# A subspace rotation with two batches of a group on each half of the TensorE array

**Profiler page.** The page is one execution under the profiler, slowest core; times in us unless marked ns, Lnnn a source line. Parts: engine busy times, 40 slices in busy tenths (PEclk is TensorE's granted clock), DMA queues, the critical chain, the costliest instruction groups (busy, mean ns, idle before and its releaser), DMA issues.

```text
span 1267.7 us, 35439 instructions
## 1 busy us (share of the span) xinstructions
PE 1194.4 (94%) x12778; PEld 949.3 (75%) x12778; DVE 910.0 (72%) x2496; ACT 788.0 (62%) x1809; POOL 749.6 (59%) x2230
## 2 busy tenths in 40 slices
PE   4899999899899999999999999999899999999997
PEld 2677777688676777778888888887777777777775
DVE  6799999766579999965575555554679999955432
ACT  3589898756479898963342333233379888874531
POOL 5656656666656656566676666667777777740000
PEclk9999999999979999999999999999969999989997
DMA  6321121242531121130210111120121111101130
GB/s 171 62 19 19 18 23 16 48 97 33 107 67 20 15 21 16 21 57 5 16 14 5 16 15 7 13 44 20 35 43 27 31 35 33 23 6 20 19 66 28
DMA packets 50319, 42.82 MB, mean 34 GB/s; under 512 B 8455, under 2 KB 45754, under 8 KB 49717
## 3 DMA queue, kind: packets, MB, share of 16 engines
q1 hardware_dynamic: 45884, 29.91, 10.9%
q0 software_dynamic: 3488, 8.52, 8.4%
q10 hardware_dynamic: 780, 2.17, 0.5%
HBM read 33.86 MB, written 3.03 MB: 29 GB/s over the span
## 4 chain that ended last, share of the span: by engine, by line
PE 82%; DVE 13%; issue 4%; ACT 2%; DMA 0%; SPq 0%; ACTq 0%; DVEq 0%
PE PS L1678 18%; PE PSA L1399 15%; PE PSA L1456 8%; PE PS L1480 8%; PE PS L1441 7%; PE PS L1399 6%; DVE BIG L544 3%; PE PSB L1651 2%; PE PS L1511 2%; PE PS L1501 2%; PE PS L1512 2%; PE PSB L1463 1%; PE PS L1506 1%; PE PS L1491 1%; DVE xh L508 1%
## 5 line engine op out<-in xcount | busy, mean ns | idle before, releaser
L1255 ACT ACTIVATE BIG<-PSA 128x512 f32<-128x512 f32 (+1 forms) x224 | 132.0, 593 | 264.1 <-PE PSA L1399 264.0
L1678 PE MATMUL PS<-w,BIG 128*128 128x144 f32 (+1 forms) x1920 | 254.7, 287 | 7.6 <-DVE BIG L818 4.1
L544 DVE TENSOR_REDUCE BIG<-PSA 128x8 f32<-128x1024 f32 x192 | 234.1, 1219 | 31.9 <-PE PSA L1456 29.9
L1678 PEld LDWEIGHTS PS<-w,BIG 128*128 128x128 f32 (+1 forms) x1920 | 245.1, 190 | 15.6 <-DVE BIG L818 4.9
L1124 ACT ACTIVATE BIG<-PSB 128x1024 f32<-128x1024 f32 x192 | 195.5, 1018 | 20.5 <-PE PSB L1463 20.3
L1456 PEld LDWEIGHTS PSA<-KK,Q 32*128 32x128 f32 x1536 | 109.9, 196 | 57.8 <-issue 41.0
L1456 PE MATMUL PSA<-KK,Q 32*128 32x128 f32 x1536 | 135.1, 294 | 14.9 <-DVE BIG L544 4.7
L1441 PE MATMUL PS<-K,qt 128*128 128x128 f32 x768 | 127.3, 293 | 10.4 <-DVE qt L539 4.8
L1463 PE MATMUL PSB<-Q,KK 32*128 32x128 f32 x1536 | 133.9, 293 | 0.0
L1480 PE MATMUL PS<-BIG,VA 128*32 128x128 f32 x3072 | 128.5, 287 | 1.1 <-DVE col L419 1.1
L1893 POOL MEMSET qprod<- 128x2 f32 x63 | 6.2, 99 | 203.0 <-DMA VB<-QA 203.0
(11 more groups left out here) (307 smaller groups left out, 2955.8 us busy)
## 6 DMA issues: line engine op xcount, KB each, us to landing
gate<-gates SPq DMA_DIRECT2D x96, 72.0 KB, 2.9
mgate<-gates SPq DMA_DIRECT2D x96, 72.0 KB, 2.7
VB<-skew POOLq DMA_DIRECT2D x16, 288.0 KB, 3.7
X<-in_x SPq DMA_DIRECT2D x4, 576.0 KB, 11.4
out<-X SPq DMA_DIRECT2D x8, 288.0 KB, 3.6
BIG<-in_skew_w SPq DMA_DIRECT2D x2, 1024.0 KB
w<-in_w SPq DMA_DIRECT2D x1, 1440.0 KB, 11.4
BIG<-in_wqkv SPq DMA_DIRECT2D x2, 584.0 KB
```

Of the source, the lines that this page charges most:

```text
L544: V.tensor_reduce(nmax.rearrange("p (s w) -> p s w", w=HP)[:, 2 * a:2 * a + 2, 3 * HD:3 * HD + G], PSA[:, :].rearrange("p (r g k) -> p r g ...
L1255: S.activation(hm[0:rows, slot, :], PS[(par * FTOT[l] + j) % 2][0:rows, :], gelu).then_inc(gelu_done, 1)
L1678: last = mm(o, hm[0:rows, slot, s * 128:(s + 1) * 128], w2[0:rows, FT * e + k, :], start=(k == 0), stop=(k == FT - 1))
```

**Timings so far.**

| what | value |
|---|---|
| measured time, median of 3 runs | 1263.58 us |
| profiled execution (its span; no other time of it is given) | 1267.7 us |
| PE busy, whole span | 1194.4 us (94%) |
| chain that ended last, by engine | PE 82%, DVE 13%, issue 4%, ACT 2% |
| PE busy in each 12 us from 1160 to 1244 us | 12.00 us, granted clock 1.00 |
| PE busy from 1244 to 1256 us | 9.53 us, granted clock 0.85 |
| PE busy from 1256 to 1268 us | 6.90 us, granted clock 0.50 |
| DVE copy of z, 64x512 (L913), x8 | mean 689 ns |
| DVE add of the MLP's result, 128x576 (L847), x8 | mean 757 ns |
| ACT copy of z·R, 64x512 (L1291), x8 | mean 592 ns |
| DVE add of the rotation, 128x288 (L919), x16 | mean 454 ns |
| PE product with attention weights, 128*32 128x128 (L1480), x3072 | 128.5 us busy |

**Task.**

```python
def _L3_cond_ref(x, cond, P, W, b):      # x (32, 128, 144), D = 64
    U, _ = jnp.linalg.qr(P)              # (144, 64)
    R = _rotation(cond, W, b)            # expm of a skew matrix: (32, 64, 64)
    z = jnp.einsum('btn,nd->btd', x, U)
    z_rot = jnp.einsum('btd,bde->bte', z, R)
    x_rot = x + jnp.einsum('btd,nd->btn', z_rot - z, U)
    return x_rot

x = _L0_cond_ref(...)   # attention + MLP of 576
x = _L1_cond_ref(...)   # attention + 4 experts
x = _L2_cond_ref(...)   # attention + MLP of 576
x = _L3_cond_ref(x, cond_1152, P, W, b)
```

**Patch.** A group's four batches are no longer all on one half of the array. Batches 0 and 1 of a group go to columns and partitions 0 to 63, batches 2 and 3 to 64 to 127. So `P0` holds the matrices of batches 4q, 4q + 1 on the lower and 4q + 2, 4q + 3 on the upper partitions, the product z has two column halves of 256 tokens, and `zr_product` and `back` alternate between the halves. `xT1` and the second part of `QU` are now 128 partitions high, with zeros in `QU` below the 16 real rows. `zs` has 128x256 for a group instead of 64x512. The copy of z·R is in two: ScalarE copies the lower half, VectorE the upper one, at a place in its program behind the MLP's add.

```diff
@@ load of the skew matrices (SyncE, layer 1)
-                    for s in range(2):
-                        sp.dma_start(P0[s * RD:(s + 1) * RD, :].rearrange("i (n j) -> i n j", n=NHALF),
-                                     skew_dram[s * NHALF:(s + 1) * NHALF, :].rearrange("n (i j) -> i n j", i=RD)).then_inc(sk_ld, 16)
+                    stored = skew_dram.rearrange("(q s t) (i j) -> s t i q j", s=2, t=2, i=RD)
+                    for s in range(2):
+                        for t in range(2):
+                            kept = P0[s * RD:(s + 1) * RD, :].rearrange("i (q t j) -> i q t j", t=2, j=RD)[:, :, t, :]
+                            sp.dma_start(kept, stored[s, t]).then_inc(sk_ld, 16)
@@ VectorE
                 def u_columns():
                     dve.wait_ge(u_ps, 1)
+                    V.memset(QU[:, 1, :], 0.0).then_inc(u_zero, 1)
                     V.tensor_copy(QU[:, 0, :], PS[3][:, 0:RD])
+                    dve.wait_ge(u_zero, 1)
                     V.tensor_copy(QU[0:C - C0, 1, :], PS[3][0:C - C0, RD:2 * RD]).then_inc(u_ev, 1)
 
                 def z_copy(q):
-                    rows = slice((q // 4) * RD, (q // 4 + 1) * RD)
                     dve.wait_ge(z_ps, q + 1)
                     wait(dve, yy_ps, q - 1)
-                    V.tensor_copy(zs[rows, (q % 2) * 512:(q % 2 + 1) * 512], PS[3][rows, :]).then_inc(z_ev, 1)
+                    V.tensor_copy(zs[:, (q % 2) * 256:(q % 2 + 1) * 256], PS[3][:, 0:256]).then_inc(z_ev, 1)
+
+                def zr_copy(q):
+                    dve.wait_ge(yy_ps, q + 1)
+                    wait(dve, o_ps, 2 * (q - 1))
+                    V.tensor_copy(ys[RD:2 * RD, (q % 2) * 256:(q % 2 + 1) * 256], PS[3][RD:2 * RD, 256:512]).then_inc(yy_ev2, 1)
@@ VectorE, dense_step
                     if m > NM:
                         z_copy(m - 2)
+                        zr_copy(m - 2)
                         rotated(m - 2)
                         return
...
                     if turned:
+                        zr_copy(m - 2)
                         rotated(m - 2)
@@ ScalarE
-                    S.activation(xT1[:, at:at + 512], PS[3][0:C - C0, :], ACT.Copy).then_inc(t_ev, 1)
+                    S.activation(xT1[:, at:at + 512], PS[3][:, :], ACT.Copy).then_inc(t_ev, 1)
...
-                    S.activation(ys[rows, (q % 2) * 512:(q % 2 + 1) * 512], PS[2][rows, :], ACT.Copy).then_inc(yy_ev, 1)
+                    S.activation(ys[0:RD, (q % 2) * 256:(q % 2 + 1) * 256], PS[2][0:RD, 0:256], ACT.Copy).then_inc(yy_ev, 1)
@@ TensorE
                 def z_product(q):
-                    rows, at = slice((q // 4) * RD, (q // 4 + 1) * RD), (q % 2) * 512
+                    at = (q % 2) * 512
                     pe.wait_ge(t_ev, q + 1)
-                    mm(PS[3][rows, :], QU[:, 0, :], xT0[:, at:at + 512], start=True, stop=False)
-                    mm(PS[3][rows, :], QU[0:C - C0, 1, :], xT1[:, at:at + 512], start=False, stop=True).then_inc(z_ps, 1)
+                    for k, xT in enumerate((xT0, xT1)):
+                        for h in range(2):
+                            last = mm(PS[3][h * RD:(h + 1) * RD, 0:256], QU[:, k, :], xT[:, at + h * 256:at + (h + 1) * 256],
+                                      start=(k == 0), stop=(k == 1))
+                    last.then_inc(z_ps, 1)
 
                 def zr_product(q):
-                    rows, at = slice((q // 4) * RD, (q // 4 + 1) * RD), (q % 2) * 512
+                    at = (q % 2) * 256
                     pe.wait_ge(z_ev, q + 1)
-                    for s in range(MT):
-                        n = (MT * q + s) % NHALF * RD
-                        last = mm(PS[2][rows, s * 128:(s + 1) * 128], P0[rows, n:n + RD],
-                                  zs[rows, at + s * 128:at + (s + 1) * 128], start=True, stop=True)
+                    for t in range(2):
+                        for h in range(2):
+                            rows, n = slice(h * RD, (h + 1) * RD), (2 * q + t) * RD
+                            last = mm(PS[2 + h][rows, h * 256 + t * 128:h * 256 + (t + 1) * 128], P0[rows, n:n + RD],
+                                      zs[rows, at + t * 128:at + (t + 1) * 128], start=True, stop=True)
                     last.then_inc(yy_ps, 1)
 
                 def back(q):
-                    rows, at = slice((q // 4) * RD, (q // 4 + 1) * RD), (q % 2) * 512
+                    at = (q % 2) * 256
                     pe.wait_ge(yy_ev, q + 1)
-                    for h in range(2):
-                        for s in (2 * h, 2 * h + 1):
-                            last = mm(PS[3 - h][:, (s % 2) * C:(s % 2 + 1) * C], ys[rows, at + s * 128:at + (s + 1) * 128],
+                    pe.wait_ge(yy_ev2, q + 1)
+                    for t in range(2):
+                        for h in range(2):
+                            rows = slice(h * RD, (h + 1) * RD)
+                            last = mm(PS[3 - h][:, t * C:(t + 1) * C], ys[rows, at + t * 128:at + (t + 1) * 128],
                                       UT[rows, :], start=True, stop=True)
-                        last.then_inc(o_ps, 1)
+                            if t == 1:
+                                last.then_inc(o_ps, 1)
```

More of the change, by code:

```diff
@@ L159, in program @@
         ROT = 5 * 512
-        xT0, xT1 = BIG[:, ROT:ROT + 1024], BIG[0:C - C0, ROT + 1024:ROT + 2048]
-        zs, ys = BIG[:, ROT + 2048:ROT + 3072], BIG[:, ROT + 3072:ROT + 4096]
+        xT0, xT1 = BIG[:, ROT:ROT + 1024], BIG[:, ROT + 1024:ROT + 2048]
+        zs, ys = BIG[:, ROT + 2048:ROT + 2560], BIG[:, ROT + 2560:ROT + 3072]
         PSA, PSB = (ctx.enter_context(nc.psum_tensor(f"PS{n}", [128, 1024], F32)) for n in ("A", "B"))
@@ L206, in program @@
         r_ps, r_ev = sem("matrix_product"), sem("matrix_step")
-        u_ps, u_ev = sem("u_turned"), sem("u_columns_ready")
+        u_ps, u_zero, u_ev = sem("u_turned"), sem("u_cleared"), sem("u_columns_ready")
+        yy_ev2 = sem("zr_copied_second")
         t_ps, t_ev, z_ps, z_ev, yy_ps, yy_ev, o_ps, o_ev, s_out = (
@@ L743, in exponent_start @@
                 def exponent_start():
-                    dve.wait_ge(sk_ld, 32)
+                    dve.wait_ge(sk_ld, 64)
                     dve.wait_ge(pv_done, 2 * NB)
@@ L1915, in _ @@
                 reflect(k)
-            pool.wait_ge(sk_ld, 32)
+            pool.wait_ge(sk_ld, 64)
             pool.dma_start(v_rows, QA[0:RD, :]).then_inc(v_st, 16)
```

**Forecast.** TensorE was taken to bound the third MLP. Six steady groups 10.5 us, less 1 for VectorE's copy, plus 1.1 for group 6 and 3.5 for group 7: 14 us saved, so 1249.5 us, 8 in 10 between 1245 and 1256.

**Outcome.** New time over old: 0.989, so faster.

The changed kernel takes 1253.34 us, the median of four runs (1245.3 to 1256.7), against 1263.86 us (1262.92 to 1267.3) for the kernel before: ratio 0.989, 95% interval 0.9854 to 0.9927 (the two medians alone give 0.9917, inside the same interval). Three executions counted further on were in a slow state with a lower clock (one of the six of that second measurement, 1262.05 us, and two of the twelve with sixteen rows); the medians have them in, the times at one clock leave them out.

What follows compares the result with a forecast made beforehand.

Steps and rivals of the forecast that it cites:

- TensorE sets the pace in the third MLP: Third MLP: TensorE is busy all of every 12 us from 1160 to 1244, so work leaving its stream leaves the time.
- Factor 0.6 for two halves: Rotation products, per group at full clock: z 2.0 to 1.2, z·R 1.05 to 0.55, back 1.25 to 0.75, together 1.75 us.
- the forecast of 1.6 us a group: Steady group of the third MLP: 1.75 us saved on the three products, less 0.15 us charged for VectorE's copy.
- The pairs come from alternating the halves in the program: Rotation products: matmuls alternating disjoint array halves overlap, as in the second MLP at 32 ns per record against 150 kept on one half.
- VectorE's second copy of z·R comes late by 0.15 us a group: Before the product back: copy of about 0.4 us behind the 0.76 us add, charged 0.15 us a group, 1 us in all.
- Six steady groups give 9.5 us: Steady groups of the third MLP: 10.5 us from the three products, less 1 us for VectorE's copy.
- Group 6: Rotation of group 6: no first product hides VectorE's copy, so its z·R gain is lost and 1.1 us is left.
- Group 7: Exposed group at half clock: products give 1.7 + 0.9 + 0.9, halved copies 0.5, later adds cost 0.5; gain 3.5 us.
- The strongest way to the other side: Rotation: halves sharing rows don't overlap, doubled weight loads, back waits over 1 us a group; about 1267 us (slower: chance 0.03).

Runs made afterwards that it cites:

- that second measurement: The changed kernel itself run again, nothing altered, against the kernel before: median 1247.64 us of six runs, ratio 0.9867.
- sixteen rows: The changed kernel with the second part of z cut from 128 rows to 16 real ones: median 1253.31 us, ratio 0.9883 to the kernel before.

**Why the prediction was right.**

The forecast was 1249.5 us, between 1245 and 1256, from 1263.58. Measured were 1253.34 us (ratio 0.989, interval 0.9854 to 0.9927) at first and 1247.64 us on a second measurement (ratio 0.9867). With the mean granted clock evened out between kernels, the change saves 13 to 15 us; the forecast was 14.

The main cause is that TensorE holds both halves of the array busy during the rotation. Before the change it was busy for 12.00 of each 12 us in this stage, so each group's shorter rotation shortened the period of the loop, from 16.02 to 14.35 us. Keeping the two halves of the product z apart in time, with all else unchanged, took the period to 15.55 us and the kernel to 1261.54 us, and z from 9.6 to 17.1 us of busy time over the eight groups. For the other two products, z·R and the product back to 144 channels, the record starts show the halves side by side; no run took them apart.

- **TensorE sets the pace in the third MLP.** Right. The timeline gives 1.89 us less of rotation a group and a period shorter by 1.67; only the wait below lies between.
- **Factor 0.6 for two halves, as a matmul's own two records can't overlap.** The factor was near, its reason was not what set it. z saved 0.98 us (2.00 to 1.02) where 0.8 was charged; z·R saved 0.42 us (forecast 0.5), the product back 0.49 (0.5). The halves run fully side by side: their first records start 7 ns apart, the next ones 6 or 7 ns in z and z·R and up to 36 ns in the product back, and one half's records follow each other as fast as before the change (in z·R every 109 ns). What keeps z·R at a factor of 0.58 is a fixed part, 0.20 us from its last record's start to the MLP's next, the same before and after.
- **The padding,** which the forecast did not speak of, gave z its surplus: with zeros below the 16 real rows the records of z follow without a seam (216 ns instead of 315 between its two parts). A variant of the changed kernel with 16 rows had z at 1.16 us, a saving of 0.84, as forecast, and a period of 14.50 us, so 1.52 us a group from the halves less the wait, and 0.15 from the padding. Padding alone took the period of the kernel before from 16.02 to 15.90 us. Without it the forecast of 1.6 us a group would have been a little high: the gain left out made up for a z·R charged too high and a wait charged too low, and that was luck.
- **The pairs come from alternating the halves in the program.** The alternation was not needed here: with each half's matmuls one after the other the period was 14.36 us and the same matmuls overlapped. With z cut so that each half has eight records instead of four, the order costs 0.49 us a group.
- **VectorE's second copy of z·R comes late by 0.15 us a group.** Right in place, a little small: the product back lost 0.24 us a group, with the copy waiting behind the MLP's add of 0.76 us. With the copy ahead of the add the period fell to 14.12 us.
- **Six steady groups give 9.5 us.** Measured 10.1 us at full clock (93.5 to 83.4 us for the six periods).
- **Group 6, the first whose step of the loop has no first product of the MLP, gains 1.1 us.** Measured 0.67 us (10.50 to 9.83): the product back waited 1.6 us for VectorE, which first had to do the add. This is the term that was most in error, in proportion; putting the copy first gave 0.96 us back.
- **Group 7, the last, which runs with nothing beside it, gains 3.5 us at half clock.** Right in size, given that clock. Wholly at half clock the last group took 12.67 us in one execution of the kernel before and 8.73 us in a variant of the changed kernel that differs in the order of the halves alone, 3.9 us less; what follows the last product became 0.3 us longer (3.3 to 3.6 us), which the forecast had at 0.5. That leaves 3.6 us. But half clock in the last group isn't given: the changed kernel also ran it in 5.9 us.

So measured, the three terms make 10.1 + 0.7 + 3.6 = 14.4 us, against 14.

The strongest way to the other side, column halves that share their rows and don't overlap, did not happen, and the waits for VectorE took 0.24 us a steady group, not 1.

What the prediction did not foresee is the spread: the changed kernel took 1240.65 to 1256.7 us in nine executions and 1262.05 us in a tenth. Most of it goes with stretches at half clock in different places (three to six in a profile, 31 to 73 us in all), at about 5.5 us for each 0.01 of mean clock. It made the first measured gain 10.5 us and the second 19. Both medians fell inside the forecast's range, which at 11 us is narrower than this spread; the test of the mechanism is the periods at full clock.

**What to carry to other kernels.**

A product that fills only half of the rows or columns took 0.51 to 0.59 of its former time here, once its batches were laid out so that two disjoint halves have work at the same time; the layout of operands and outputs must allow it from the start. Alternate the halves in the program: with four records (two f32 matmuls) a half the order made no difference, with eight it cost 0.49 us a group. Where the parts of one product use different numbers of rows, padding the smaller with zeros is worth trying: it saved 0.12 to 0.15 us a group. When a copy is handed to a second engine to feed such a product, look at what stands ahead of it in that engine's program: here one add of 0.76 us cost 0.24 us in each group. Where executions differ in clock, compare periods in the steady part at full clock, and not medians of four executions.

**What the runs showed of the hardware.**

- TensorE does not start matmuls strictly in the order of the program. With the lower half's four records of z first in the program, the upper half's first record starts 13 ns after the lower half's first, ahead of three of the lower half's that stand before it in the program; with 8 and 16 records in the lower half it starts as soon as no more than three of them have not yet started. "TensorE: Matmul & The Clock Gate" of the Trainium skill says, in its Part 3 on packing small matmuls, that matmuls keep program order in start and end; for the starts of two column halves this case's records differ, and the measurement decides. Their ends were not read.
- Two halves that are both ready start 6 to 7 ns apart and stream at the full rate each: eight records of 256 columns in 1.02 us, four in 1.01 us. "TensorEngine Tiling (Array Packing)" of the Trainium skill says under Key Properties that tiles operate independently; this trace agrees.
- A change of the rows in use from 128 to 16 adds 99 ns between two records of a half (315 against 216 ns). The same page of the Trainium skill says there that a change of the tiling mode drains the engine; the seam agrees, with this number.
- Loads of 64 columns of weights hide almost wholly behind 64 columns of data when the halves alternate: z took 1.15 us in pieces of 64 and 1.08 in pieces of 256 columns.
- The half clock fell on the last group in some executions of a kernel and not in others: the group took 8.1 and 5.9 us in two executions of the same code.
